# One load queue for the lead, a first pair split by tile and by high and low parts, and x1 windows read from padded rows

### Which function is being tuned?

```python
def _L0_cond_ref(x, embedding, ...):      # weights mixed per sample
    h = gelu(embedding @ W0 + b0)
    h = gelu(h @ W1 + b1)
    att = softmax(h @ W2 + b2)
    agg_w = einsum('bk,koi->boi', att, weight[..., 0])
    agg_b = att @ bias_k
    return einsum('boi,bih->boh', agg_w, x) + agg_b[:, :, None]

x = x + attention(_L0_cond_ref(x, cond_128, ...))   # sign weights with scales, 32 heads, 8 kv heads
x = x + ffn(conv(x, cond_128, ...))                 # grouped convolution of 9 taps, then 2 of 8 experts of rank 16
```

### What does the change do?

Loads: all go out from SyncE's queue; the packed layer weights come in three parts instead of two; ScalarE issues none.

First pair: its weights are mixed by tile. The bias is no longer accumulated in the mixing banks for the first pair but added by VectorE, as for the others (`mix_bias_first` has one matmul in place of four). The projection of the first pair is written as high and low parts of each half (`project_first`).

Windows: x1 is stored in four pieces as 32 padded rows, each of 16 runs of 130 values, and one load with an overlapping source reads the three shifts. The pads are cleared once.

The lists of calls of all engines are reordered. The core of the diff:

```diff
-            act.dma_start(x_all[:, 0:2, :], pair_rows[0]).then_inc(in_pair[0], 16)
-            act.dma_start(mix_w_sb[:, :, :], mix_w).then_inc(in_mix_w, 16)
...
-            first = COND["b2"].stop
+            first, layers = COND["b0"].stop, COND["b2"].stop
...
             sp.dma_start(cond_sb[:, 0:first], cond_pack[:, 0:first]).then_inc(in_cond, 16)
-            sp.dma_start(cond_sb[:, first:], cond_pack[:, first:]).then_inc(in_own, 16)
+            sp.dma_start(cond_sb[:, first:layers], cond_pack[:, first:layers]).then_inc(in_layers, 16)
+            sp.dma_start(cond_sb[:, layers:], cond_pack[:, layers:]).then_inc(in_own, 16)
+            sp.dma_start(mix_w_sb[:, :, :], mix_w).then_inc(in_mix_w, 16)
+            load_pair(0)
...
             def to_window(t):
-                rows = x1_dram[t * P:(t + 1) * P, :]
+                rows = win_rows[t % 2]
+                runs = rows[0:TOKENS * win_w].rearrange("(c ph sg m) -> ph sg c m", c=MEMBERS_IN, ph=PHASES, m=STEPS + 2)
                 sp.wait_ge(x1_ready, t + 1)
-                sp.dma_start(rows, x1[:, t, :]).then_inc(x1_stored, 16)
-                sp.wait_ge(x1_stored, 16 * (t + 1))
-                if t == 0:
-                    sp.wait_ge(win_cleared, 4)
+                reached(sp, windowed[t % 2], 16 * (t // 2))
+                for ph in range(PHASES):
+                    sp.dma_start(runs[ph, :, :, 1:1 + STEPS], x1[:, t, STEPS * ph:STEPS * (ph + 1)]).then_inc(x1_stored, 16)
+                sp.wait_ge(x1_stored, 16 * PHASES * (t + 1))
                 reached(sp, conv_done, t - 1)
-                for shift in range(3):
-                    sp.dma_start(x1_win[t % 2][TOKENS * shift:TOKENS * (shift + 1), :, :, 2 - shift:2 - shift + STEPS]
-                                 .rearrange("p s g m -> p (s g) m"),
-                                 rows.rearrange("(sg c) (ph m) -> (c ph) sg m", c=MEMBERS_IN, m=STEPS)
-                                 ).then_inc(windowed, 16)
+                sp.dma_start(x1_win[t % 2].rearrange("p s g m -> p (s g m)"),
+                             bass.AP(rows.tensor, rows.offset, [[1, 3], [win_w, TOKENS], [1, win_w]])).then_inc(windowed[t % 2], 16)
...
-            def mix_bias_first(b):
+            def mix_bias_first():
                 pe.wait_ge(outer_b_ready, 1)
-                for a in range(2):
-                    mm(ps_mixed[b][:, cols(a, PAIR)], ones[0:TILES * MIXES, :], bias_columns(slice(0, 2)), start=(a == 0), stop=False)
+                mm(ps_aggb[0][:, 0:PAIR], ones[0:TILES * MIXES, :], bias_columns(slice(0, 2)), start=True,
+                   stop=True).then_inc(aggb_done, 1)
...
+            def project_first(part, half, blocks=range(BLOCKS)):
+                pe.wait_ge(hi_ready if part is mixed_hi else lo_ready, half + 1)
...
+                for n in blocks:
+                    dst = bank[PROJECT_BANK[0][n // 2][0]][:, cols(n % 2, PAIR)]
+                    for ph in (2 * half, 2 * half + 1):
+                        last = mm(dst, qkv_sign[:, ph, n * P:(n + 1) * P], part[:, ph, 0:PAIR],
+                                  start=(part is mixed_hi and ph == 0 and n % 2 == 0),
+                                  stop=(part is mixed_lo and ph == PHASES - 1 and n % 2 == 1))
...
# TensorE's list of calls, the lead
             cond_layers()
+            spread_shares()
             conv_context()
-            spread_shares()
-            mix_bias_first(0)
-            mix_bias_first(1)
-            mix(0, 0)
-            mix(0, 1)
+            mix_bias_first()
+            mix(0, 0, (0,))
+            mix(0, 1, (0,))
+            mix(0, 0, (1,))
+            mix(0, 1, (1,))
             mix_bias_rest()
+            project_first(mixed_hi, 0)
             mix(1, 0)
-            project(0, 0)
             mix(1, 1)
-            project(0, 1)
-            project(0, 2)
+            project_first(mixed_lo, 0)
+            project_first(mixed_hi, 1)
+            mix(2, 0)
+            project_first(mixed_lo, 1, (0, 1))
+            project_first(mixed_lo, 1, (2, 3))
+            project_first(mixed_lo, 1, (4, 5))
             turn_scale_v()
-            mix(2, 0)
             project(1, 0)
             total_bound()
+            project(1, 1)
             mix(2, 1)
+            mix(3, 0)
             score(0)
-            project(1, 1)
-            mix(3, 0)
+            mix(3, 1)
             project(1, 2)
...
# VectorE's list of calls, the tail
-            finish(0)
             gate_top(2)
             gate_masks(2)
             gate_weights(2)
             gate_apply(2)
+            scale_y(7, safe_o)
             bias_conv(4)
             bias_conv(5)
-            scale_y(7, safe_o)
             finish(1)
```

More of the change, by code:

```diff
@@ L162, in build @@
         g_fin = guards[:, 2 * ROWS:3 * ROWS].bitcast(I32)
-        x1_dram = nc.dram_tensor("x1_turned", (ROWS, HIDDEN), F32, kind="Internal").ap()
+        win_rows = [nc.dram_tensor(f"x1_rows{n}", (TOKENS * win_w + 2,), F32, kind="Internal").ap() for n in range(2)]
         bank = [ctx.enter_context(nc.psum_tensor(f"bank{n}", [P, HIDDEN], F32)) for n in range(8)]
@@ L222, in build @@
         x1_stored = sem("x1_stored")
-        windowed, conv_done, conv_biased = sem("windowed"), sem("conv_done"), sem("conv_biased")
+        windowed = [sem(f"windowed{n}") for n in range(2)]
+        conv_done, conv_biased = sem("conv_done"), sem("conv_biased")
         convT_done, convT_copied = sem("convT_done"), sem("convT_copied")
@@ L313, in _ @@
                 n = tiles.stop - tiles.start
+                if tiles.start:
+                    pool.wait_ge(agg_ready, 2)
                 pool.tensor_tensor(outer_b[:, tiles, :, :],
@@ L375, in _ @@
             spread_keys(2)
+            spread_keys(3)
+            normalise(0, 1)
+            normalise(1, 0)
             spread_values(0)
-            normalise(0, 1)
             spread_values(1)
-            clear_windows()
-            normalise(1, 0)
-            spread_keys(3)
             normalise(1, 1)
-            spread_values(2)
[L384 to L389, removed]
+            normalise(2, 0)
+            spread_keys(4)
+            spread_keys(5)
+            residual(0)
+            normalise(2, 1)
+            spread_values(2)
             normalise(3, 0)
             normalise(3, 1)
+            residual(1)
             normalise(4, 0)
+            spread_values(3)
+            spread_keys(6)
+            normalise(4, 1)
             spread_values(4)
-            normalise(4, 1)
-            spread_keys(6)
-            residual(1)
+            normalise(5, 0)
+            residual(2)
             spread_keys(7)
-            normalise(5, 0)
             normalise(5, 1)
-            residual(2)
+            spread_values(5)
+            residual(3)
             normalise(6, 0)
-            spread_values(5)
+            normalise(6, 1)
+            residual(4)
             spread_values(6)
-            normalise(6, 1)
-            residual(3)
+            spread_values(7)
             normalise(7, 0)
-            residual(4)
             normalise(7, 1)
-            spread_values(7)
             residual(5)
@@ L449, in keep_conv_bias, with spread_mix_bias @@
                 nc.scalar.activation(conv_bias[:, :], ps_convb[:, 0:SAMPLES], ACT.Copy).then_inc(convb_ready, 1)
[L451 to L454, removed]
+            def spread_mix_bias(i):
+                act.wait_ge(aggb_done, 1 if i == 0 else 2)
+                if i < 2:
+                    nc.scalar.activation(aggb_bc[:, cols(i, PAIR)], ps_aggb[0][:, cols(i, PAIR)], ACT.Copy).then_inc(aggb_ready, 1)
+                else:
+                    nc.scalar.activation(aggb_bc[:, 2 * PAIR:], ps_aggb[1][:, :], ACT.Copy).then_inc(aggb_ready, 1)
             def sum_rows(n, before):
@@ L530, in copy_gatedT @@
                 nc.scalar.activation(gatedT[:, t % 2, :], ps_ffn(t)[:, PAIR:PAIR + P], ACT.Copy).then_inc(gatedT_copied, 1)
+            turn_shares()
             sign_qkv(0)
+            sign_qkv(1)
             keep_conv_bias()
-            turn_shares()
-            sign_qkv(1)
+            spread_mix_bias(0)
+            sum_x(0)
             sign_qkv(2)
-            sum_x(0)
+            high_part(0, 0)
             sign_qkv(3)
-            high_part(0, 0)
+            sum_x(1)
+            spread_mix_bias(1)
             high_part(0, 1)
-            sum_x(1)
-            spread_mix_bias()
             sum_rows(0, 0)
@@ L545, in _ @@
             sum_rows(4, 2)
+            high_part(1, 0)
+            spread_mix_bias(2)
+            high_part(1, 1)
             sum_x(2)
-            high_part(1, 0)
-            high_part(1, 1)
             sum_x(3)
@@ L557, in _ @@
             sum_rows(BLOCKS + 0, 3)
-            high_part(2, 0)
             scale_qkv(1, 1)
             sum_rows(BLOCKS + 2, 4)
+            high_part(2, 1)
+            scale_qkv(1, 2)
+            sign_wo(0)
+            sign_wo(1)
+            scale_qkv(1, 3)
             exponents(0, 0)
```

(232 more changed lines are left out.)

105 lines of the change are left out of this document (49 added, 56 removed).

### Where does the old version spend its time?

How to read it: one execution, slowest core, us unless ns; L and a number is a source line. 1 busy time by engine, 2 the same in 40 slices (tenths; PEclk the granted TensorE clock), 3 DMA queues, 4 the chain that set the end, 5 groups by cost and what they waited for, 6 DMA issues and landing times. The chain is left out here.

```text
span 137.0 us, 2543 instructions
## 1 busy us (share of the span) xinstructions
PE 118.1 (86%) x882; PEld 90.6 (66%) x882; DVE 94.4 (69%) x246; ACT 62.8 (46%) x138; POOL 48.6 (36%) x58
## 2 busy tenths in 40 slices
PE   0659999991999997999999999999999449999960
PEld 0547869990997987798987876865866106564720
DVE  0049349856995979999878949787467605667862
ACT  4478179944076576644855542455332100323320
POOL 1118000003106594696448964966421003000000
PEclk9999999999689999999999999999999955999999
DMA  3999999100000000000390178878685949398123
GB/s 74 373 386 427 389 422 397 53 0 5 0 0 5 0 0 0 5 2 0 109 199 3 77 145 169 158 151 162 150 183 124 205 117 211 109 218 296 77 92 138
DMA packets 18173, 19.27 MB, mean 141 GB/s; under 512 B 944, under 2 KB 13936, under 8 KB 17776
## 3 DMA queue, kind: packets, MB, share of 16 engines
q1 hardware_dynamic: 17744, 18.45, 48.9%
q10 hardware_dynamic: 416, 0.66, 1.3%
HBM read 14.91 MB, written 4.19 MB: 139 GB/s over the span
## 5 line engine op out<-in xcount | busy, mean ns | idle before, releaser
L1192 PE MATMUL bank<-mixed_hi,qkv_sign 128*128 128x256 f32 x96 | 24.8, 298 | 0.0
L355 POOL TENSOR_TENSOR probs<-probs,row_inv 128x512 f32<-128x512 f32 x16 | 17.1, 1069 | 20.4 <-DVE row_inv L856 20.3
L1193 PE MATMUL bank<-mixed_lo,qkv_sign 128*128 128x256 f32 x96 | 23.8, 288 | 0.0
L1192 PEld LDWEIGHTS bank<-mixed_hi,qkv_sign 128*128 128x128 f32 x96 | 19.2, 200 | 0.3 <-issue 0.3
L1193 PEld LDWEIGHTS bank<-mixed_lo,qkv_sign 128*128 128x128 f32 x96 | 19.1, 199 | 0.0
L337 POOL TENSOR_TENSOR keys_diag<-kv,keymask 128x512 f32<-128x512 f32 x8 | 8.7, 1099 | 20.9 <-DVE calm L825 20.9
L361 POOL TENSOR_TENSOR x_all<-x_all,o_out 128x512 f32<-128x512 f32 x8 | 10.3, 1282 | 16.0 <-DVE o_out L870 16.0
L500 ACT ACTIVATE probs<-probs 128x512 f32<-128x512 f32 x16 | 9.9, 628 | 8.6 <-DVE probs L846 8.4
L1270 PE MATMUL bank<-wo_sign,attn_hi 128*128 128x512 f32 x32 | 13.3, 415 | 0.0
L506 ACT ACTIVATE probsT<-bank 128x512 f32<-128x512 f32 x16 | 9.5, 596 | 7.1 <-PE bank L1246 6.8
L1270 PE MATMUL bank<-wo_sign,attn_lo 128*128 128x512 f32 x32 | 12.6, 393 | 0.0
(11 more groups left out here) (139 smaller groups left out, 217.4 us busy)
## 6 DMA issues: line engine op xcount, KB each, us to landing
rows_sb<-x_turned SPq DMA_DIRECT2D x24, 256.0 KB, 4.5
x_turned<-x_all SPq DMA_DIRECT2D x8, 256.0 KB, 3.6
out_rows<-x_all SPq DMA_DIRECT2D x8, 256.0 KB, 2.5
qkvT_sb<-in_qkvT SPq DMA_DIRECT2D x4, 384.0 KB, 5.9
x_all<-in_x_rows SPq DMA_DIRECT2D x3, 512.0 KB, 11.4
rows_sb<-in_qkv_rows SPq DMA_DIRECT2D x1, 1536.0 KB, 10.6
rows_sb<-in_wo_rows SPq DMA_DIRECT2D x1, 1024.0 KB, 14.2
woT_sb<-in_woT SPq DMA_DIRECT2D x1, 1024.0 KB, 16.1
```

Of the source, the lines that this page charges most:

```text
L355: pool.tensor_tensor(probs[:, t % 2, h, :, :], probs[:, t % 2, h, :, :], row_inv[:, t % 2, h, :].unsqueeze(2).to_broadcast([P, HALF, TOKENS]),
L1192: mm(dst, w, mixed_hi[:, ph, cols(i % 2, PAIR)], start=(ph == 0 and n % 2 == 0), stop=False)
L1193: last = mm(dst, w, mixed_lo[:, ph, cols(i % 2, PAIR)], start=False, stop=(ph == PHASES - 1 and n % 2 == 1))
```

### How fast was the old version?

| | before |
|---|---|
| time, median of 3 runs | 139.63 us (139.35 to 140.24) |
| the profiled execution's own time | 138.77 us |
| its span | 137.0 us |
| TensorE matmul busy | 118.1 us (86%) |
| VectorE busy | 94.4 us (69%) |
| ScalarE busy | 62.8 us (46%) |
| GpSimd busy | 48.6 us (36%) |
| TensorE's longest waits | 3.9 us for the first load, 3.6 us for a window's load, 3.0 us before the first scores |
| 24 window loads (256 KB each), median to landing | 4.5 us |
| 8 stores of x1 (256 KB each), median to landing | 3.6 us |

### Faster or slower?

The kernel now needs 73.7% more time.

| | before | after |
|---|---|---|
| time, median of 10 runs each | 139.77 us (138.54 to 140.31) | 243.52 us (240.95 to 245.91) |
| ratio to before | | 1.737, 95% interval 1.729 to 1.746 |
| span of the profiled execution | 137.0 us | 241.4 us |
| TensorE matmul busy | 118.1 us | 135.2 us |
| TensorE waits for window loads | 3.6 us | 88.1 us |

What follows compares the result with a forecast made beforehand. From about 10 to 109 us the kernel was taken to run at TensorE's pace. Gains of 3 (lead), 4 (first scores) and 4 us (tail) sum to 11, less 1 for new waits: 139.6 - 10 = 129.6 us, between 125.5 and 135.0.

Steps and rivals of the forecast that it cites:

- The tail: Seventh and last tiles: window loads in long rows drain sooner, last output scaling moves ahead; gain 4 of 7 us.
- The rival: Padded stores take twice as long, convolutions stall TensorE, some 4 us more in the tail, about 143.5 us; slower 0.07.
- The first scores: TensorE's idling and slow clock at the first scores: a projection and mixing block put ahead fill it; gain 4 of 5 us.
- The 1 us that the sum took off for new waits among the engines: Whole kernel: 1 us taken off the summed gain of 11 us for new waits among five engines with fixed orders.
- The lead: Kernel's start, up to the first projection: one bias matmul of four, mixing following at once, smaller first load; gain 3 us.

### Why was the prediction wrong?

The forecast was 129.6 us and faster; the kernel took 243.5 us. The main cause is one dimension of one load. The load that reads the three shifts at once has a source of 3 x 32 x 2080 elements, and with 3 outermost only three of the 16 DMA engines carried it (a DMA share of 0.19, where the loads at the kernel's start show 1.03): 18.2 us for 780 KB. With the two outer dimensions swapped, the same rows and bytes in one load, it took 5.7 us and the kernel 145.9 us; with 6 outermost the share was 0.39 and the kernel took 183.3 us; with the shifts' offsets taken away but 3 still outermost it stayed at 240.9 us.

How 18 us for a load become most of 104 us: each tile's padded store is issued behind the load of the tile before, on the same queue, and the next load waits for that store. The eight tiles therefore follow at 19 to 20 us. TensorE's waits for windows grew by 84.5 us (88.1 - 3.6), its matmuls by 17.1 us (135.2 - 118.1), as after each wait it runs at the lower clock (the convolution's eight matmuls take 1.94 us there, 1.07 us before), and its wait before the first scores by 2.4 us: 104.0 us, where the span grew by 104.4 us.

Point by point:

- The tail, where long rows were to let the window loads drain sooner and the last output scaling was to move ahead, a gain of 4 us: the long rows are the step that failed. That step weighed the length of the pieces and not how many engines the load's shape allows. Fewer and longer pieces did not help even on 16 engines: with the padded rows alone in the kernel before, read by three loads, it took 144.6 us, 1.039 times as long as before, and the tiles followed in 7.2 us instead of 6.5. Which part of that is due to the four stores in place of one, and which to the reads, was not tried; the record points to the stores, as their four issues hold SyncE for 2.46 us in place of 0.34 to 0.49 us, while a load lands in 4.3 us in place of 4.5. The scaling did its work once the loads were quick: SyncE waited 3.0 us for the last tile's x1 before, and not at all with the load cut into three.
- The rival, that padded stores take twice as long and the kernel 143.5 us: the right place, the wrong part and far too small a price. The stores looked slow (SyncE waited 112.1 us for them), but with the load cut into three that wait fell to 19.4 us, with the same stores.
- The first scores, where a projection and a mixing block put ahead of them were to fill 4 of 5 us: the work moved, but the gain turned into a loss. The same change moves GpSimd's clearing of the window rows ahead of the first spread of keys and makes it 3.59 us long; the scores started at 38.79 us instead of 34.02. The step looked at TensorE's list of calls and not at GpSimd's, on which those scores depend. With the load cut into three the kernel took 144.9 us; with the clearing also put back as it was, of the pads alone and later, the wait was gone and the time was 140.9 us. The 1 us that the sum took off for new waits among the engines was too little for this one wait.
- The lead, a gain of 3 us: right at its start, mis-sized at its end. One bias matmul took 1.22 us in place of 3.78 us for four, and the first projection began at 16.95 instead of 20.25 us. But the second pair's projection, ahead of which both kernels do the same work, began at 27.09 us, before at 27.74: 0.7 us. Part of the rest is order, as one mixing block of 1.1 us that stood before the first projection now follows it. Part is how late TensorE became fast: the first twelve projection matmuls took 2.73 us, the next twelve 1.62 us. That differs between executions: with the load cut into three, with its dimensions swapped, without the offsets and with 6 outermost, which all have the same lead, the second pair's projection began at 25.55 to 25.66 us, a gain of about 2.1 us; with the old clearing put back it began at 28.68 us, a loss of 0.9 us.

### What carries over to other kernels?

Before a load's bytes and pieces are weighed, look at its outermost count on both sides: here it set how many DMA engines worked (share 0.19 with 3 outside, 0.39 with 6), and the small count cost about 98 us (243.5 against 145.9 with the dimensions swapped), where longer pieces were to gain at most 4. A load that is slow while the profile's DMA share is low is the sign; swapping two dimensions of its source tests it in one run. A wait put down to a store can belong to a load ahead of it on the same queue, and when a list of calls is reordered, the lists of the engines that feed it must be read too.

### What did the runs show of the hardware?

Halving each engine's bytes did not halve the load: with 3 and 6 outside in its source it took 18.2 and 10.9 us, and 5.7 us with 32. Each of the three engines moved 19 GB/s (58 / 3); at the start of the kernel before each of the 16 moved 26 GB/s (409 / 16).

While GpSimd cleared rows (34.10 to 37.69 us), a VectorE instruction on four elements per partition took 3.25 us and ended with the clearing; with the clearing moved it took 0.16 us, as before (0.15 us). The Trainium skill, "SBUF — State Buffer", section "Who interferes with whom", says that VectorE in some modes, which instructions like this one can enter, shares ports with GpSimd, and that whoever comes second is blocked for the whole instruction of the other. The trace agrees in part: the 3.25 us cover the rest of the first of two memsets of 1.82 us, and the whole of the second as well, which began while VectorE was already waiting.

When TensorE becomes fast in the lead varies between executions of the same list of calls: the first twelve projection matmuls of the first pair took 2.73 us in the changed kernel, but 1.65 us with its load cut into three and 2.93 us with the old clearing put back as well. That there are two rates is seen in the sixteen mixing matmuls, 3.78 us at 10.39 us and 1.95 us at 19.51 us. The column of the granted clock hides it, as it reads 1.00 from 10 us on: the trace's first clock record, of the full level, begins at 19.3, 15.1 and 22.6 us in these three kernels, close to where the matmuls become fast, and the column counts time without a record as 1.00. Differences of a us or two in the lead are read from several runs, not from one trace.
